# Attention values packed into contiguous bf16 rows before TensorE reads them, in a two-layer graph network

### What does this kernel compute?

```
# layer 0: graph attention, 8 heads of 64 units, 16 graphs of 1024 nodes
feats = einsum('bnf,hfu->bhnu', X, W)
dense = e_self[..., :, None] + e_neigh[..., None, :]
dense = leaky_relu(dense, 0.2) + NEG_BIG * (1.0 - A)
att = softmax(dense, axis=-1)
out = relu(einsum('bhij,bhju->bhiu', att, feats) + b)
x = layernorm(x + out)
# layer 1: mean over neighbours, then a linear layer on [x, agg]
agg = einsum('bij,bjf->bif', adj, x) / max(deg, EPS)
x = layernorm(x + relu(einsum('bnf,of->bno', concat([x, agg]), W)))
```

### Which lines change?

For heads 1 to 7 the first part is copied by GpSimd and the second by ScalarE into one bf16 tensor, `rows_bf`, with rows of 66 elements (132 bytes), of which 65 are used; TensorE reads them there. VectorE writes the third part straight into the same tensor, for all heads. Head 0 reads its first two parts as before. The adjacency words `adj_word` and a small set-up tensor `wa32` now share memory with other tensors. TensorE waits for the two copies before it begins a head. `VALUES_AT` names the key tile at which each head's values are made, which stays the same.

```diff
+    PACKED_FROM = 1
+    VALUES_AT = {(h - 1) * T + (4 if h > 1 else 6): h for h in range(1, H)}
...
-        adj_word = sb("adj_word", [P, WORD_SLOTS, N], U16)
+        ROW_BF = U1 + 1
+        rows_bf = sb("rows_bf", [P, PARTS, 4 * T * ROW_BF], BF16)
+        packed = rows_bf[:, :, :].rearrange(
+            "p r (s k t u) -> p r s k t u", s=2, k=2, t=T)[:, :, :, :, :, 0:U1]
+        adj_word = rows_bf[:, :, :].rearrange("p r n -> p (r n)")[:, 0:WORD_SLOTS * N].bitcast(U16).rearrange(
+            "p (s n) -> p s n", s=WORD_SLOTS)
...
-        third = sb("third", [P, 2, 2, T, ROW], BF16)[:, :, :, :, 0:U1]
...
-        val = [(upper_half(val32[i]), upper_half(rest32[i]), third[:, i]) for i in range(2)]
+        val = [(upper_half(val32[i]), upper_half(rest32[i]), packed[:, 2, i]) for i in range(2)]
...
-        wa32 = sb("wa32", [P, KC, SC], F32)
+        wa32 = key_w[:, 0].rearrange("p t h -> p (t h)").rearrange("p (c n) -> p c n", c=KC)
...
+                for h in range(PACKED_FROM, H):
+                    pool.wait_ge(val_f32.sem, val_f32.at(b, h + 2))
+                    pool.tensor_copy(packed[:, 0, h % 2], val[h % 2][0]).then_inc(first_packed.sem, 1)
...
+                def pack_second(h):
+                    act.wait_ge(val_rest.sem, val_rest.at(b, h + 2))
+                    copy(packed[:, 1, h % 2], val[h % 2][1]).then_inc(second_packed.sem, 1)
...
                 for g in range(H * T):
+                    if g - STEP_SLOTS - 1 in VALUES_AT and VALUES_AT[g - STEP_SLOTS - 1] >= PACKED_FROM:
+                        pack_second(VALUES_AT[g - STEP_SLOTS - 1])
                     make_step(g)
...
-                    if jt == (4 if h else 6) and h < H - 1:
-                        value_parts(b, h + 1)
+                    if g in VALUES_AT:
+                        value_parts(b, VALUES_AT[g])
...
+                    parts = val[h % 2]
+                    if h >= PACKED_FROM:
+                        parts = [packed[:, part, h % 2] for part in range(PARTS)]
...
-                                         val[h % 2][part][:, kind, jt, :],
+                                         parts[part][:, kind, jt, :],
...
                     pe.wait_ge(val_p2.sem, val_p2.at(b, h + 2 if h else 1))
+                    if h >= PACKED_FROM:
+                        pe.wait_ge(first_packed.sem, first_packed.at(b, h - PACKED_FROM + 1))
+                        pe.wait_ge(second_packed.sem, second_packed.at(b, h - PACKED_FROM + 1))
```

More of the change, by code:

```diff
@@ L247, in gat_sage_kernel @@
         val_p2 = signal("val_p2", H + 1)
+        first_packed = signal("first_packed", H - PACKED_FROM)
+        second_packed = signal("second_packed", H - PACKED_FROM)
         sums_ps = signal("sums_ps", H * GROUPS)
```

### What does the profiler show before the change?

One profiled execution on the slowest core, in us unless ns is written; L12 is line 12 of the kernel. 1 busy time (PEld: TensorE's weight loads), 2 busy tenths in 40 slices (PEclk: granted clock), 3 DMA queues, 4 the chain that ended last, 5 costly groups with the idle time before them and its releaser, 6 DMA issues.

```text
span 3278.0 us, 124485 instructions
## 1 busy us (share of the span) xinstructions
PE 3228.9 (99%) x56896; PEld 2745.0 (84%) x56896; DVE 2351.1 (72%) x4224; ACT 1866.4 (57%) x2456; POOL 284.0 (9%) x251
## 2 busy tenths in 40 slices
PE   7999999999999999999999999999999999999998
PEld 6969789697896978979788797987979879697895
DVE  6858678586785857858578585875858768586685
ACT  4646456474664746647465474664737556465563
POOL 0010200102011020100201002020020200202001
PEclk9999999999999999999999999999999999999999
DMA  7153162421615225252252513425144151431501
GB/s 216 57 114 100 51 158 66 110 97 52 156 62 120 84 60 154 63 130 67 71 145 61 142 55 79 142 58 141 53 100 121 57 146 62 106 110 51 140 30 52
DMA packets 368653, 314.48 MB, mean 96 GB/s; under 512 B 285056, under 2 KB 285056, under 8 KB 368128
## 3 DMA queue, kind: packets, MB, share of 16 engines
q1 hardware_dynamic: 368128, 306.52, 34.2%
HBM read 205.26 MB, written 34.08 MB: 73 GB/s over the span
## 4 chain that ended last, share of the span: by engine, by line
PE 90%; DVE 5%; DMA 3%; ACT 1%; issue 1%; SPq 0%; DVEq 0%; POOL 0%; ACTq 0%
PE six L901 78%; PE pair L901 10%; DVE mask L734 2%; DMA s_bc<-self_scores 1%; DMA self_scores<-sc_row 1%; PE pair L925 1%; PE six L925 1%; DVE rest L644 1%; DVE x_parts L640 1%; ACT step L500 0%; DVE trl L866 0%; ACT trh L465 0%; DMA adj_nat<-in_adj_dram 0%; DVE feat L678 0%; DVE third L646 0%
## 5 line engine op out<-in xcount | busy, mean ns | idle before, releaser
L901 PE MATMUL six<-x_parts,mask 128*128 128x65 bf16 x16384 | 1546.9, 192 | 8.8 <-DVE mask L734 7.6
L901 PEld LDWEIGHTS six<-x_parts,mask 128*128 128x128 fp8e4 x16384 | 1536.0, 97 | 16.5 <-issue 8.2
L901 PE MATMUL six<-third,mask 128*128 128x65 bf16 x16384 | 1546.6, 192 | 2.4 <-issue 2.0
L901 PE MATMUL six<-rest,mask 128*128 128x65 bf16 x16384 | 1546.9, 195 | 1.2 <-issue 1.2
L901 PEld LDWEIGHTS six<-third,mask 128*128 128x128 fp8e4 x16384 | 1536.3, 98 | 4.2 <-issue 4.2
L901 PEld LDWEIGHTS six<-rest,mask 128*128 128x128 fp8e4 x16384 | 1530.9, 96 | 1.5 <-issue 0.8
L500 ACT ACTIVATE step<-s_bc,n_step 128x1024 uint16<-128x1024 f32 x1024 | 1089.3, 1137 | 363.6 <-DVE mask L734 344.0
L734 DVE TENSOR_TENSOR mask<-adj_t,step 128x1024 uint16<-128x1024 uint16 x1024 | 649.9, 685 | 47.6 <-ACT step L500 47.1
L901 PE MATMUL six<-adj_t,x_parts 128*128 128x512 fp8e4 x1536 | 386.4, 380 | 9.8 <-DVE trl L866 5.4
L443 POOL TENSOR_TENSOR s_bc<-feat,rden 128x512 f32<-128x512 f32 x112 | 124.8, 1119 | 2742.2 <-DVE s_bc L779 2728.6
L901 PEld LDWEIGHTS six<-adj_t,x_parts 128*128 128x128 f16 x1536 | 146.2, 98 | 200.1 <-DVE trl L866 13.2
(11 more groups left out here) (125 smaller groups left out, 4560.7 us busy)
## 6 DMA issues: line engine op xcount, KB each, us to landing
s_bc<-self_scores SPq DMA_DIRECT2D x128, 512.0 KB, 3.8
mask<-in_adj_dram SPq DMA_DIRECT2D x64, 512.0 KB, 4.4
adj_nat<-in_adj_dram SPq DMA_DIRECT2D x64, 512.0 KB, 4.3
xs<-in_x_dram SPq DMA_DIRECT2D x128, 256.0 KB, 4.2
out_dram<-mask SPq DMA_DIRECT2D x128, 256.0 KB, 3.4
adj_nat<-in_x_dram SPq DMA_DIRECT2D x64, 256.0 KB, 5.8
step<-in_x_dram SPq DMA_DIRECT2D x64, 256.0 KB, 4.0
xs<-in_L_gnn_W_dram SPq DMA_DIRECT2D x1, 2048.0 KB, 13.3
```

The costliest lines, as they stand in the source:

```text
L901: return pe.matmul(o, l, r, start=start, stop=stop, skip_group_check=True)
```

### How fast was the old version?

| | |
|---|---|
| median of 3 runs | 3283.79 us (3280.23 to 3284.34) |
| profiled execution | 3279.78 us, span 3278.0 us |
| TensorE busy | 3228.9 us (99%) |
| VectorE busy | 2351.1 us (72%) |
| ScalarE busy | 1866.4 us (57%) |
| GpSimd busy | 284.0 us (9%) |
| chain that ended last | TensorE 90%, of which the matmuls of L901 into `six` 78% |
| granted TensorE clock, mean | 0.997 of full speed |

### Did it help?

New time over old: 1.0102, so slower.

| | before | after |
|---|---|---|
| median | 3282.03 us | 3315.01 us (3313.32 to 3319.44) |
| ratio | 1 | 1.0102, 95% interval 1.0085 to 1.012 |
| span of the profiled execution | 3278.0 us | 3317.6 us |

The account below looks back on a forecast made before the run. The prediction took TensorE's matmuls to bound the head stage. From 3284 us it subtracted 43 us for faster packed reads and added 4 us for the copies, giving 3245 us, range 3165 to 3296 us.

Parts of the forecast that it names:

- Step 1: Head stage: TensorE is the bound and never idle; a head of 384 matmuls takes 11.98 us, 31.2 ns each.
- Step 2: Head matmuls reading the second part: packing saves 3 ns on each of 14336, 43 us; nothing counted for the first part.
- Step 3: Head stage: 112 added copies each on GpSimd and ScalarE, perhaps 1.2 us each, mostly covered by slack; 4 us charged.
- The way to slower that the prediction named: Packed head matmuls: rows off 16-byte multiples cost 1 ns each, 43 us more, 3327 us; slower overall had 0.18.

### Why was the prediction wrong?

The prediction was 3245 us, 1.2% faster; the kernel took 3315.0 us, 1.0% slower than 3282.0 us. Below, a quiet head is one in which VectorE handles no transposed block of the next graph, and the length of a head is the distance between the points where VectorE takes the sums of two successive heads.

**The main cause.** GpSimd's copy of the first part keeps VectorE's next operation waiting. That operation, which writes the third part, took 1.98 us in the changed kernel instead of 1.25 us, in each of the 112 packed heads, 82 us in all. It did so with GpSimd's copy alone (1978 ns, 3321.6 us), and not with ScalarE's copy alone (1245 ns, 3280.5 us). With the same packed words read by TensorE but the first part copied by ScalarE as well, the kernel took 3259.6 us, 55 us less than the changed kernel. The masks that VectorE makes after the values came late: TensorE's waits for them rose from 7.6 to 58.5 us, and with ScalarE making both copies they were 15.8 us.

The traces show that the two engines take turns. In the changed kernel VectorE's second-part operation ran from 939.13 to 940.38 us; GpSimd's copy began at 939.16, was recorded for 2.13 us and ended at 941.29, 0.91 us after that operation; VectorE's third-part operation was due at 940.41 and ended at 942.39, 1.1 us after the copy. When the copy began beside a mask operation of 0.68 us instead, its record was only 1.46 us long, again some 0.9 us from the end of the mask, and the masks took the delay, 0.81 us for each copy. The page "SBUF — State Buffer" of the Trainium skill, section "SBUF: two separate sides", has a rule of this form: VectorE operations with two SBUF inputs and GpSimd operations that read SBUF take a shared port pair by an exclusive lock held for the whole instruction, while ScalarE has ports of its own. All of this agrees with the trace: subtract and mask are both two-input operations, both were held up (by 0.73 and 0.81 us) for most of the 0.9 us that the copy itself worked, and ScalarE's copies held up neither.

**Step 1, TensorE is the bound of the whole head stage and never idle there: true only of the quiet heads.** The prediction read one stretch, where VectorE waits for TensorE, and took it for all heads. In two to three heads of each graph VectorE also handles one or two transposed blocks of the next graph, and in those its own sequence sets the pace. Its 1.37 us of idle time in such a head is a wait for ScalarE's copy of the block, which comes after steps that waited for VectorE's masks: a link of that sequence and no slack. Two measurements show it: the interval with two blocks grew from 12.85 to 13.58 us, by just the 0.73 us of the hold-up; and with ScalarE making both copies it stayed at 12.85 us in most graphs, although TensorE was then 0.4 us a head faster elsewhere.

**Step 2, packed reads make TensorE faster: right in kind.** A quiet head went from 11.98 to 11.71 us, and to 11.57 us where GpSimd was out of the way, so 0.4 us for 384 matmuls, or about 1.1 ns each. With both copies made but the words read in place it was back at 11.93 to 11.98 us. The prediction expected 3 ns on the third of the matmuls that read the second part, and nothing on the first part. Either part packed alone gave only some 0.1 us a head and both together 0.4 us, so the medians of the records before (196 ns for the second part, 192 for the first) did not tell which part would gain. In time, packing both parts without GpSimd was worth 3259.6 - 3287.2 = -28 us against the same kernel with nothing packed, where 43 were forecast.

**Step 3, the cost of the copies, charged with 4 us: this is the step that failed.** The copies were ready in time, and their duration was foreseen tolerably. The prediction did name the delay: GpSimd may hold VectorE up by a microsecond in some heads, and VectorE's own waits take most of it. The size was near (0.73 us), but it came in every packed head. In quiet heads VectorE's waits did take all but 0.14 us of it (11.71 against 11.57 us); where VectorE sets the pace they took nothing. Having GpSimd make the first copy cost 52 to 55 us, not 4. By the mean lengths it was 4.0 us a graph against the kernel with both copies on ScalarE: 2.4 us in the three intervals in which VectorE handles transposed blocks, 0.7 us between the values of head 1 and the first sums, and 0.4 us in the three quiet heads behind them. The prediction compared VectorE's load with the time of a head (10.2 of 11.98 us). Even in a quiet head the load is not what counts, but the time from the release of the head's sums to the next mask that TensorE needs. TensorE begins a head at about the time when VectorE takes the sums of the one before (935.58 us), and needs the sixth mask of that head five key tiles later, 5 x 11.57 / 8 = 7.23 us by its undisturbed pace, so at 942.8 us. VectorE does sums, one mask and the values first, then that mask: from 942.31 to about 943.0 us. By this reckoning, good to some tenths of a microsecond, that is some 0.2 us late in every quiet head, near the 0.14 us that 11.71 us has over 11.57; without the hold-up it would be 0.5 us early. The trace has the wait at that place: between 942.9 and 943.1 us TensorE's weight loads, without a gap in the rest of that head, were busy for 0.11 of 0.2 us. The run with GpSimd's copy moved behind the third part fits this: VectorE lost as much, but only from the seventh mask on; quiet heads took 11.57 us and the whole kernel 3285.9 us.

**A part that was not in the sum: the memory layout.** With nothing packed, but the third part and the shared buffers laid out as in the change, the kernel took 3287.2 us against 3279.4 us, about 8 us more. The prediction had no term for it. The stretch between the last head and the next graph's values was 0.8 us longer, and layer-1 matmuls with 512 columns had median records of 390 to 396 instead of 389 ns. Which address or which shared buffer does it was not tried.

**The sum as measured:** 8 us lost to the layout, 28 us gained by packing both parts on ScalarE, 55 us lost by having GpSimd make the first copy. These are the steps between four measured times (3279.4, 3287.2, 3259.6 and 3315.0 us), so that they add up to 35.6 us is no test of them; the +33 us of the result is against 3282.0 us for the same kernel before. The forecast was -43 and +4. The way to slower that the prediction named, rows that no longer begin at multiples of 16 bytes, played no part: with the third part alone in such rows quiet heads took 11.93 to 11.98 us, no more than before.

### What carries over to other kernels?

Work moved to GpSimd is not free for VectorE just because GpSimd was idle: here a copy recorded for 1.45 to 2.13 us delayed two-input VectorE operations by 0.73 to 0.81 us each time, while the same copy on ScalarE delayed none. Before charging a delay to slack, look in each kind of stretch for the point where the delayed engine next has to deliver, since busy shares hide a burst that ends just in time. Where a delay can't be avoided, its place matters: behind the mask that TensorE needs first instead of ahead of it, a hold-up of the same size cost 25 to 29 us less.

### What was not expected of the hardware?

A matmul with a 65-column bf16 operand took on average about 1.1 ns less when all three parts lay packed than when two of them were the upper halves of 32-bit words (11.57 against 11.98 us for 384 matmuls, two thirds of them changed). One part alone gave 0.1 us of the 0.4 us, and why both together give more is open. The packed rows differ from the old ones in three things, the step between words (2 against 4 bytes), the pitch of the rows (132 against 288 bytes) and the address; no run tells them apart for the first two parts.

With everything packed the starts were still 30.1 ns apart (11.57 us / 384), so packing accounts for about 1 of the 31.2 ns before; what sets the rest was not tried.
